# A vision-tower layer on one core: the drain's work in another order, and B and C kept in eight copies in HBM

## The chip, the cores and the metric

The kernel runs on one core of a Trainium2 chip. The metric is device time in microseconds of one execution. Before the change the median of three runs is 610.53 us.

## The reference, cut to what matters

A batch of 128 images is cut into 64 patches each; a token layer, a state-space layer with residual and a mixture of experts with residual follow. Cut to the lines that the change concerns:

```python
tokens = einsum('bpi,hi->bph', patches, W) + b          # 2352 inputs, 128 outputs, 8320 tokens with the class tokens
h = tokens * pos_embed
dt, Bm, Cm = split(hs @ hs_proj_w.T, [8, 16])            # 8 states
dA = exp(delta[..., None] * A); dBu = delta * B * u
x = dA_i * x + dBu_i; y = einsum('bdn,bn->bd', x, C_i)   # scan over 65 tokens
h = h + concat(v, y + u * D) @ out_proj_w.T
# top-1 of 6 experts, a block of 256 rows at a time
out = x + gate * (gelu(layernorm(x) @ w1[e]) @ w2[e])
```

## The kernel before, in words

**The main loop.** The 128 images are worked in G = 16 groups of 8. TensorE runs 19 tiles of the token matmul for group c (`tok_ktile`, L384) and puts the later stages of groups c-1 and c-3 between them: `front`, `variance`, `project` of c-1, `out_proj` and `rows` of c-3. x comes in six slots of three tiles (`load_slot`, L297 to L300, 768 KB each into all 128 partitions of `ring`) and a rest tile (`load_rem`, L295). A slot is loaded again as soon as TensorE has used it. All of this is issued from SP's queue, in the order written in the loop from L350 on: after slot 2 the store of B and C (`store_bc`), after slot 3 their spreading (`spread_bc`), then slots 4 and 5.

**B and C.** `project(k)` leaves B and C of 8 states for both halves of a group in 32 rows of 260 numbers. ScalarE copies them to `bcs` (L648). `store_bc(k)` (L302 to L306) writes them to the HBM tensor `bcd[k % 2]`, 32 rows of 1040 bytes. `spread_bc(k)` (L308 to L316) waits for that store, and reads 16 rows as one stretch of 16,640 bytes into each of 64 partitions of `bcr`, once for partitions 0 to 63 and once for 64 to 127. VectorE uses them in `inputs(k)` (L829) ahead of the scan (L886) and in `times_c(k)` (L834) behind it; `state_sum(k)` (L840, L844) adds over the states and writes `vu`, which `out_proj(k)` (L471) on TensorE waits for.

**The experts.** Tokens are routed in three batches of 32, 20 and 13 tiles of 128 tokens. For a batch VectorE runs `route_mask` (L946 to L964), `route_ranks` (L972), `route_gate` (L979 to L998), `route_slots` (L1003 to L1011) and `route_list` (L1018 to L1056), with `ranks` (L502) on TensorE between mask and ranks. POOL scatters the rows of the batch to `expert_scratch` (L1176), one indirect DMA a tile. SP waits for list and scatter in `batch_there(b)` (L320), which for the last batch also writes six blocks of padding (L325), and loads blocks of 256 rows (`load_rows`, L333) and expert weights (`load_weights`, L339 and L342). The batches hold 11, 10 and 17 blocks, 38 in all.

**A block** a goes through a pipeline of steps (`expert_step`, one on each engine): VectorE normalises the rows (`norm_rows`, L1067), TensorE transposes them (L512), does the up-projection of block a-1 (L521), the down-projection of block a-2 (L533) and transposes block a-3 back (L544); ScalarE copies and applies gelu (L697, L703, L710); VectorE adds gate and residual (`gated`, L1079); POOL stores two indirect DMAs (L1184). In VectorE's `expert_step(a)`, `gated(a)` comes first and then `norm_rows(a + 6)`. `xnr` holds 4 normalised blocks, `xs_sb` 14 blocks of rows, the weights 3 blocks.

**The drain.** Behind the main loop the last groups' scan, sums, projections and statistics are laced with the expert steps, in an order written out for each engine: TensorE from `front(G - 1)` on, ScalarE from `rstd(G - 1)` on, VectorE from `evacuate(G - 1)` on. The engines meet only through semaphores, so an instruction that waits holds everything behind it on its engine. On POOL the scatters of batches 0 and 1 come ahead of all stores; those of batch 2 are put behind the stores of blocks 10, 11 and 12.

Of the kernel before, what the change touches and what calls it, by code (L numbers as in the profile page):

```python
# [5 lines left out]
F32 = mybir.dt.float32  # L6
# [41 lines left out]
NXT = SURE[LAST]  # L48
NX = max(NXB)
NU, NW, NY, NN = 14, 3, 6, 4  # L50
EPS = 1e-5
GATE_EPS = 1e-9

# [20 lines left out]
def tower(nc, x_main, x_rem, w_main, w_rem, early, late, w1, w2, consts, out):  # L74
    ctx = ExitStack()
    with ctx:
# [3 lines left out]
        def sem(name):  # L80
            return ctx.enter_context(nc.semaphore(name))
# [80 lines left out]
        psZ, psB, psO, psR = ps[2:6]  # L162

        xsd = nc.dram_tensor("expert_scratch", [(E * RB + 1) * XR, RW], F32).ap()
        bcd = nc.dram_tensor("bc_scratch", [2, 32, FW], F32).ap()


        flat_ring = ring[:, :, :].rearrange("p a b -> p (a b)")
# [60 lines left out]
        s_zbc = sem("s_zbc")  # L229
        s_bc_out = sem("s_bc_out")  # L230
        s_bcw = sem("s_bcw")
        s_bcr = sem("s_bcr")
        s_zo = sem("s_zo")
        s_delta = sem("s_delta")
        s_dA = sem("s_dA")
# [51 lines left out]
        def _(sp):  # L287
# [14 lines left out]
            def store_bc(k):  # L302
                sp.wait_ge(s_bc_out, k + 1)
                if k >= 2:
                    sp.wait_ge(s_bcr, 32 * (k - 1))
                sp.dma_start(bcd[k % 2], bcs[:, :]).then_inc(s_bcw, 16)  # L306

            def spread_bc(k):  # L308
                sp.wait_ge(s_bcw, 16 * (k + 1))
                if k >= 2:  # L310
                    sp.wait_ge(s_dbu, k - 1)
                    sp.wait_ge(s_hc, k - 1)
                for half in range(2):
                    src = bcd[k % 2, 16 * half:16 * half + 16, :].rearrange("(o j) f -> o (j f)", o=1)
                    sp.dma_start(bcr[CH * half:CH * half + CH, k % 2, :],
                                 src.broadcast_to([CH, 2 * NS * FW])).then_inc(s_bcr, 16)  # L316

            blocks = xsd.rearrange("(n t p) d -> n p t d", t=2, p=128)

            def batch_there(b):  # L320
                sp.wait_ge(s_route, b + 1)
                if b == LAST:
                    for e in range(E):
                        row = sp.value_load(tail_of[0:1, e:e + 1], min_val=0, max_val=E * RB * XR - XR)
                        sp.dma_start(xsd[ds(row, XR), :].rearrange("(t p) d -> p t d", t=2), pad[:, :, :]).then_inc(s_pad, 16)  # L325
                    sp.wait_ge(s_pad, 16 * (E + 1))
                sp.wait_ge(s_scat[b], 16 * (BATCH[b][1] - BATCH[b][0]))

            def load_rows(a):
                if a >= NU:  # L330
                    sp.wait_ge(s_add[a % NU], 32 * (a // NU))
                i = sp.value_load(block_of[0:1, a:a + 1], min_val=0, max_val=DUMMY)
                sp.dma_start(xs_sb[:, a % NU, :, :], blocks[ds(i, 1)].rearrange("o p t d -> (o p) t d")).then_inc(s_xs[a % NU], 16)  # L333
# [35 lines left out]
                    for a in range(NW, NXB[0]):  # L369
                        load_rows(a)  # L370

            for a in range(NW, NXT):
                if a + 1 in BASE:
                    batch_there(BASE.index(a + 1))
                if NXB[0] <= a + 1 < NXT:
                    load_rows(a + 1)
                load_weights(a)

            for i in range(NU):
                sp.wait_ge(s_add[i], 32 * len(range(i, NXT, NU)))  # L380
# [2 lines left out]
        def _(pe):  # L383
# [91 lines left out]
            def rows(k):  # L475
                pe.wait_ge(s_h2, k + 1)
                for t in range(TT):
                    dst = (psR if t < 2 else psO)[:, (t % 2) * IW:(t % 2 + 1) * IW]
                    m = pe.matmul(dst, h2T[:, t * 128:t * 128 + 128], iw[:, :], start=True, stop=True)  # L479
                    if t % 2 == 1:  # L480
                        m.then_inc(s_tr, 1)
# [88 lines left out]
            project(G - 1)  # L570
            expert_step(0)
            ranks(1, G - 2)
            for a in range(1, 6):
                expert_step(a)
            out_proj(G - 2)
            expert_step(6)
            rows(G - 2)
            for a in range(7, 10):
                expert_step(a)
            out_proj(G - 1)  # L580
            expert_step(10)
            rows(G - 1)
            class_out()
            expert_step(11)
            class_row()
            for a in range(12, 14):
                expert_step(a)
            ranks(2, G)
            for a in range(14, NXT + 3):
                expert_step(a)  # L590

        @block.scalar
        def _(act):
# [147 lines left out]
            route_exp(1)  # L741
            decay(G - 1)
            gelu_tables()
            for a in range(0, 6):
                expert_step(a)
            class_columns(G - 2)
            expert_step(6)
            copy_rows(G - 2)
            for a in range(7, 10):
                expert_step(a)  # L750
            class_columns(G - 1)
            expert_step(10)
            copy_rows(G - 1)
            expert_step(11)
            act.wait_ge(s_tr, 2 * G + 1)
            nc.scalar.activation(hrow[:, NT - 1, 0:IW], psR[:, 0:IW], ACT.Copy).then_inc(s_hrow, 1)
            expert_step(12)
            log_exp_tables()
            route_rstd(2, G + 1)
            route_exp(2)  # L760
            gelu_tables()
            for a in range(13, NXT + 2):
                expert_step(a)

        @block.vector
        def _(dve):
# [58 lines left out]

            def inputs(k):
                dr()
                dve.wait_ge(s_bcr, 32 * (k + 1))
                nc.vector.tensor_tensor(by_state(dB[:, :]), du[:, :].rearrange("p (o f) -> p o f", o=1).broadcast_to([128, NS, FW]),  # L829
                                        by_state(bcr[:, k % 2, 0:NS * FW]), ALU.mult).then_inc(s_dbu, 1)  # L830

            def times_c(k):
                dr()
                nc.vector.tensor_tensor(dB[:, :], dB[:, :], bcr[:, k % 2, NS * FW:2 * NS * FW], ALU.mult).then_inc(s_hc, 1)  # L834
# [245 lines left out]
                                                       scalar=x[:, O_GA:O_GA + 1], in1=x[:, 0:D], op0=ALU.mult, op1=ALU.add)  # L1080
                i.then_inc(s_ys, 1)

            AHEAD = 6

            def expert_step(a):
                gated(a)
                norm_rows(a + AHEAD)

            for c in range(G):
                if live(c - 1):  # L1090
# [34 lines left out]
            softplus(G - 1)  # L1125
            norm_rows(0)
            norm_rows(1)
            scan(G - 2)
            norm_rows(2)
            route_ranks(1)  # L1130
            route_gate(1)
            norm_rows(3)
            route_slots(1)
            norm_rows(4)
            stats(G - 3)
            times_c(G - 2)
            norm_rows(5)
            expert_step(0)
            state_sum(G - 2)
            expert_step(1)  # L1140
            inputs(G - 1)
            expert_step(2)
            residual(G - 2)
            route_list(1)
            expert_step(3)
            scan(G - 1)
            expert_step(4)
            times_c(G - 1)
            expert_step(5)
            state_sum(G - 1)  # L1150
            stats(G - 2)
            expert_step(6)
            residual(G - 1)
            expert_step(7)
            class_residual()
            expert_step(8)
            stats(G - 1)
            class_stats()
            expert_step(9)
            route_mask(2)  # L1160
            expert_step(10)
            route_gate(2)
            expert_step(11)
            route_ranks(2)
            route_slots(2)
            expert_step(12)
            route_list(2)
            for a in range(13, NXT):
                expert_step(a)

# [92 lines left out]
```

## Time and profile before

| | us |
|---|---|
| median of three runs | 610.53 |
| lowest and highest | 610.46 and 614.75 |
| the profiled execution, its own time | 614.59 |
| its span in the profile | 612.7 |

The rows further down come from that one profiled execution. Times in them are microseconds from the start of its span, unless marked ns. An engine name with a q (SPq) is the queue of that engine, which issues DMAs. L12 is line 12 of the kernel. A releaser behind an arrow is what ended an idle time; PEclk is the granted clock of TensorE as a share of full speed.

### The profile page before, as it was taken

What the parts mean: (1) busy time and instruction counts of PE and PEld (TensorE: products, weight loads), DVE (VectorE), ACT (ScalarE), POOL (GpSimd) and SP (SyncE); (2) the same over time, 40 slices, a digit from 0 to 9 for tenths busy, and PEclk for the clock granted to TensorE, in tenths of its full rate; (3) what the DMA queues carried; (4) which work ended last, traced back from release to release, by engine and by line L of the source; (5) the groups of instructions that cost most, each with busy time, mean ns of one, the idle gap of its engine ahead of it and who ended that gap; (6) DMA issues with size and microseconds to landing.
All of it is one profiled execution on the core that took longest, in us unless ns stands there. A gap on an engine that the chain in (4) does not pass through costs nothing.

```text
span 612.7 us, 7179 instructions
## 1 busy us (share of the span) xinstructions
PE 543.9 (89%) x1961; PEld 305.9 (50%) x1961; DVE 389.6 (64%) x833; ACT 253.3 (41%) x495; POOL 159.2 (26%) x145
## 2 busy tenths in 40 slices
PE   6999989999999999999988999569949794999990
PEld 2443334434434434444433443248838683888880
DVE  1123877978978988999989888896943450222210
ACT  0144535535534534544444355544415442344440
POOL 0000000000000000000058870018873257555453
PEclk9999999999999999999999999659969798799996
DMA  8969999999999999999999996985544365677730
GB/s 334 391 215 212 331 285 273 353 275 271 351 269 292 336 254 310 347 248 309 334 246 344 318 294 200 248 176 159 163 123 135 106 193 141 209 207 200 198 106 0
DMA packets 47271, 149.41 MB, mean 244 GB/s; under 512 B 7072, under 2 KB 20051, under 8 KB 45184
## 3 DMA queue, kind: packets, MB, share of 16 engines
q1 hardware_dynamic: 41648, 138.36, 74.8%
q0 software_dynamic: 4512, 8.87, 4.3%
q10 hardware_dynamic: 1072, 1.73, 0.9%
q8 instruction: 16, 0.26, 0.2%
q14 instruction: 23, 0.19, 0.1%
HBM read 138.55 MB, written 11.10 MB: 244 GB/s over the span
## 4 chain that ended last, share of the span: by engine, by line
PE 41%; DMA 24%; DVE 12%; POOL 7%; issue 7%; DVEq 4%; SPq 1%; ACT 1%; ACTq 1%; POOLq 0%
PE ps L392 18%; DMA ring<-x_main 15%; PE ps_up L521 6%; PE ps L533 6%; POOL expert_scratch L1176 6%; DMA bc_scratch<-bcs 5%; DVEq L768 4%; DMA par<-late 2%; DVE dB L840 2%; POOL tokens_out L1184 2%; DVE dB L834 2%; PE ps L457 1%; PE ps L479 1%; DMA expert_scratch<-hrow,slot 1%; PE ps L456 1%
## 5 line engine op out<-in xcount | busy, mean ns | idle before, releaser
L392 PE MATMUL ps<-ring,wt 128*128 128x512 f32 x576 | 273.0, 610 | 11.7 <-DMA ring<-x_main 11.7
L1176 POOL DMA_INDIRECT expert_scratch<-hrow,slot x65 | 85.0, 1308 | 385.7 <-DVE slot L1011 366.8
L392 PEld LDWEIGHTS ps<-ring,wt 128*128 128x128 f32 x576 | 103.8, 191 | 138.9 <-issue 119.2
L1184 POOL DMA_INDIRECT tokens_out<-ys,ring x76 | 74.0, 973 | 58.2 <-DVE ys L1079 40.0
L521 PE MATMUL ps_up<-wt,ring 128*128 128x256 f32 x304 | 80.3, 412 | 2.7 <-ACT wt L697 1.9
L533 PE MATMUL ps<-ring 128*128 128x256 f32 x304 | 73.8, 387 | 0.3 <-ACT wt L710 0.3
L1067 DVE TENSOR_SCALAR wt<-ring 128x128 f32<-128x128 f32 x76 | 22.9, 362 | 80.3 <-DMA ring<-expert_scratch 80.3
L886 DVE TENSOR_TENSOR_SCAN dB<-dA,dB 128x2080 f32<-128x2080 f32 x16 | 71.9, 4492 | 1.5
L663 ACT ACTIVATE dA<-delta,acol 128x256 f32<-128x256 f32 x128 | 52.8, 495 | 33.0 <-DVE delta L898 33.0
L521 PEld LDWEIGHTS ps_up<-wt,ring 128*128 128x128 f32 x304 | 60.2, 209 | 11.2 <-issue 3.4
L533 PEld LDWEIGHTS ps<-ring 128*128 128x128 f32 x304 | 59.6, 196 | 9.2 <-issue 0.6
L703 ACT ACTIVATE ring<-ps_up 128x1024 f32<-128x1024 f32 x38 | 38.9, 1024 | 55.8 <-PE ps_up L521 55.8
L829 DVE TENSOR_TENSOR dB<-du,bcr 128x2080 f32<-128x2080 f32 x16 | 37.2, 2326 | 7.0 <-DMA bcr<-bc_scratch 6.1
L1079 DVE SCALAR_TENSOR_TENSOR ys<-ps,ring 128x128 f32<-128x128 f32 x76 | 22.9, 342 | 27.9 <-PE ps L544 27.9
L840 DVE TENSOR_TENSOR dB<-dB 128x1040 f32<-128x1040 f32 (+2 forms) x48 | 37.9, 791 | 4.2 <-issue 0.5
L834 DVE TENSOR_TENSOR dB<-dB,bcr 128x2080 f32<-128x2080 f32 x16 | 37.2, 2325 | 1.5
L855 DVE TENSOR_TENSOR vh<-ps_up,rs 128x256 f32<-128x256 f32 x32 | 12.0, 417 | 32.1 <-ACT rs L629 32.1
L627 ACT ACTIVATE rs<-ps_up,epsc 128x256 f32<-128x256 f32 x16 | 7.6, 474 | 57.6 <-PE ps_up L444 57.6
L471 PE MATMUL ps<-vu,par 64*128 64x256 f32 x128 | 20.0, 436 | 11.6 <-DVE vu L844 11.6
L870 DVE SCALAR_TENSOR_TENSOR cv<-vh,par,cv 128x260 f32<-128x260 f32 x64 | 28.4, 486 | 2.4
L635 ACT ACTIVATE vu<-cv 128x520 f32<-128x520 f32 x16 | 10.2, 637 | 40.7 <-DVE cv L870 40.7
L710 ACT ACTIVATE wt<-ps 128x256 f32<-128x256 f32 x38 | 14.6, 384 | 29.3 <-PE ps L533 29.3
(165 smaller groups left out, 499.6 us busy)
## 6 DMA issues: line engine op xcount, KB each, us to landing
ring<-x_main SPq DMA_DIRECT2D x96, 768.0 KB, 12.9
bcr<-bc_scratch SPq DMA_DIRECT2D x32, 1040.0 KB, 11.0
ring<-w SPq DMA_DIRECT2D x76, 256.0 KB, 3.1
ring<-expert_scratch SPq DMA_DIRECT2D x38, 138.0 KB, 2.8
ring_rem<-x_rem SPq DMA_DIRECT2D x16, 96.0 KB, 15.9
tokens_out<-ys,ring POOLq DMA_INDIRECT x76, 3.0
wt<-w_main ACTq DMA_DIRECT2D x6, 192.0 KB, 9.2
expert_scratch<-hrow,slot POOLq DMA_INDIRECT x65, 3.7
```

Of the source, the lines that this page charges most:

```text
L392: m = pe.matmul(psT[c % 2][:, :], wt[:, t, :], ring[:, t // SK, (t % SK) * CW:(t % SK + 1) * CW], start=(t == 0), stop=False)
L521: m = pe.matmul(ps_up[:, c * XR:c * XR + XR], w1e[:, b % NW, c * 128:c * 128 + 128], xe[:, b % 2, :], start=True, stop=True)
L533: m = pe.matmul(psDn[:, 0:XR], w2e[:, b % NW, c * 128:c * 128 + 128], hid[:, b % 2, c, :], start=(c == 0), stop=(c == 3))
L663: i = nc.scalar.activation(by_image(by_state(dA[:, k % 2, :])[:, n, :], L)[:, :, 1:L], by_image(delta[:, :], L)[:, :, 1:L], ACT.Exp, scale ...
L703: nc.scalar.activation(hid[:, b % 2, :, :], ps_up[:, :].rearrange("p (c f) -> p c f", c=4), ACT.Gelu).then_inc(s_hid, 1)
L829: nc.vector.tensor_tensor(by_state(dB[:, :]), du[:, :].rearrange("p (o f) -> p o f", o=1).broadcast_to([128, NS, FW]), by_state(bcr[:, k % ...
L834: nc.vector.tensor_tensor(dB[:, :], dB[:, :], bcr[:, k % 2, NS * FW:2 * NS * FW], ALU.mult).then_inc(s_hc, 1)
L840: nc.vector.tensor_tensor(dB[:, 0:w * FW], dB[:, 0:w * FW], dB[:, w * FW:2 * w * FW], ALU.add)
L870: i = nc.vector.scalar_tensor_tensor(out=dst, in0=src, scalar=w[:, tap:tap + 1], in1=dst, op0=ALU.mult, op1=ALU.add)
L886: nc.vector.tensor_tensor_scan(dB[:, :], dA[:, k % 2, :], dB[:, :], 0.0, ALU.mult, ALU.add).then_inc(s_scan, 1)
L1176: nc.gpsimd.indirect_dma_start(out=xsd, out_offset=bass.IndirectOffsetOnAxis(ap=slot[:, t:t + 1], axis=0), in_=hrow[:, t, :], in_offset=No ...
L1184: nc.gpsimd.indirect_dma_start(out=out.rearrange("b l d -> (b l) d"), out_offset=bass.IndirectOffsetOnAxis(ap=x[:, O_TK:O_TK + 1].bitcast( ...
```

## The change

The HBM tensor for B and C gets a dimension of NR = 8 copies. The store writes all eight from the one `bcs`; each half's spread reads copy r into its own eight partitions. The semaphore of the spread is split in two, one for each buffer. In the drain, VectorE's `expert_step(a)` normalises block a + 4 ahead of `gated(a)`; the slots of batch 1 are computed ahead of the scan of group 14; the list of batch 1 comes later; the sums, residuals and statistics of the last groups are laced with other blocks; mask, gate, ranks and slots of batch 2 come about one block earlier. TensorE and ScalarE are shifted to match by one step. SP waits for a batch only behind the weights of the batch before, loads three blocks of rows then, and keeps three ahead.

```diff
+NR = 8
-        bcd = nc.dram_tensor("bc_scratch", [2, 32, FW], F32).ap()
+        bcd = nc.dram_tensor("bc_scratch", [2, NR, 32, FW], F32).ap()
-        s_bcr = sem("s_bcr")
+        s_bcr = [sem(f"s_bcr{i}") for i in range(2)]
             def store_bc(k):
-                    sp.wait_ge(s_bcr, 32 * (k - 1))
-                sp.dma_start(bcd[k % 2], bcs[:, :]).then_inc(s_bcw, 16)
+                    sp.wait_ge(s_bcr[k % 2], 32 * (k // 2))
+                sp.dma_start(bcd[k % 2].rearrange("r p f -> p r f"),
+                             bcs[:, :].rearrange("p (o f) -> p o f", o=1).broadcast_to([32, NR, FW])).then_inc(s_bcw, 16)
             def spread_bc(k):
-                    src = bcd[k % 2, 16 * half:16 * half + 16, :].rearrange("(o j) f -> o (j f)", o=1)
+                    src = bcd[k % 2, :, 16 * half:16 * half + 16, :].rearrange("r (o j) f -> r o (j f)", o=1)
                     sp.dma_start(bcr[CH * half:CH * half + CH, k % 2, :],
-                                 src.broadcast_to([CH, 2 * NS * FW])).then_inc(s_bcr, 16)
+                                 src.broadcast_to([NR, CH // NR, 2 * NS * FW])).then_inc(s_bcr[k % 2], 16)
-            for a in range(NW, NXT):
-                if a + 1 in BASE:
-                    batch_there(BASE.index(a + 1))
-                if NXB[0] <= a + 1 < NXT:
-                    load_rows(a + 1)
-                load_weights(a)
+            for b in range(1, LAST + 2):
+                end = BASE[b] if b <= LAST else NXT
+                for a in range(max(BASE[b - 1], NW), end):
+                    if b > 1 and a + 3 < end:
+                        load_rows(a + 3)
+                    load_weights(a)
+                if b <= LAST:
+                    batch_there(b)
+                    for a in range(BASE[b], BASE[b] + 3):
+                        load_rows(a)
# TensorE
-            for a in range(1, 6):
+            for a in range(1, 5):
                 expert_step(a)
             out_proj(G - 2)
-            expert_step(6)
+            expert_step(5)
             rows(G - 2)
-            for a in range(7, 10):
+            for a in range(6, 9):
                 expert_step(a)
             out_proj(G - 1)
+            expert_step(9)
+            rows(G - 1)
             expert_step(10)
-            rows(G - 1)
             class_out()
             expert_step(11)
             class_row()
-            for a in range(12, 14):
-                expert_step(a)
+            expert_step(12)
             ranks(2, G)
-            for a in range(14, NXT + 3):
+            for a in range(13, NXT + 3):
                 expert_step(a)
# VectorE
-            AHEAD = 6
             def expert_step(a):
+                norm_rows(a + NN)
                 gated(a)
-                norm_rows(a + AHEAD)
```

VectorE's order behind `norm_rows(1)`, before and after (ES is `expert_step`):

```
before: scan 14, norm 2, ranks 1, gate 1, norm 3, slots 1, norm 4, stats 13, times_c 14, norm 5, ES 0, state_sum 14,
        ES 1, inputs 15, ES 2, residual 14, list 1, ES 3, scan 15, ES 4, times_c 15, ES 5, state_sum 15, stats 14,
        ES 6, residual 15, ES 7, class_residual, ES 8, stats 15, class_stats, ES 9, mask 2, ES 10, gate 2, ES 11,
        ranks 2, slots 2, ES 12, list 2, ES 13 ...
after:  ranks 1, gate 1, slots 1, scan 14, norm 2, norm 3, times_c 14, state_sum 14, ES 0, inputs 15, ES 1, scan 15,
        residual 14, ES 2, times_c 15, ES 3, state_sum 15, ES 4, stats 13, list 1, ES 5, stats 14, residual 15,
        ES 6, class_residual, ES 7, stats 15, ES 8, class_stats, mask 2, ES 9, gate 2, ES 10, ranks 2, slots 2,
        ES 11, list 2, ES 12 ...
```

ScalarE follows TensorE: `class_columns(G - 2)` behind step 4, `copy_rows(G - 2)` behind step 5, `class_columns(G - 1)` behind step 8, `copy_rows(G - 1)` behind step 9, and the tables, `route_rstd(2)` and `route_exp(2)` ahead of step 12 where they were behind it.

## Rows read from the trace of the kernel before

**Rows 1.** Windows of 25 us: length, busy us by engine, PEclk, DMA share, GB/s.
```profile
140.00:165.00 25.00, 25.00 (x78) 10.85 (x77) 21.58 (x37) 11.15 (x25) 0.00 (x0) 1.00 0.95 297
...
390.00:415.00 25.00, 15.35 (x43) 11.13 (x44) 21.97 (x63) 12.93 (x26) 2.84 (x3) 0.50 0.83 211
...
515.00:540.00 25.00, 18.46 (x80) 15.96 (x81) 5.70 (x20) 7.15 (x11) 15.26 (x17) 0.80 0.62 180
```

**Rows 2.** Windows of 2 us in the main loop, same columns.
```profile
116.00:118.00 2.00, 2.00 (x6) 0.83 (x5) 1.85 (x4) 0.94 (x3) 0.00 (x0) 1.00 1.03 424
...
124.00:126.00 2.00, 2.00 (x7) 0.90 (x6) 1.84 (x2) 0.00 (x0) 0.00 (x0) 1.00 0.99 208
126.00:128.00 2.00, 2.00 (x8) 0.65 (x7) 1.02 (x3) 0.38 (x1) 0.00 (x0) 1.00 0.90 191
...
142.00:144.00 2.00, 2.00 (x5) 0.52 (x4) 1.83 (x11) 1.83 (x5) 0.00 (x0) 1.00 0.62 257
```

**Rows 3.** DMA issues: queue, count, KB each, median us to landing.
```profile
bcr<-bc_scratch SPq DMA_DIRECT2D x32, 1040.0 KB, 11.0
...
expert_scratch<-pad SPq DMA_DIRECT2D x7, 138.0 KB, 4.4
bc_scratch<-bcs SPq DMA_DIRECT2D x16, 32.5 KB, 5.4
```

**Rows 4.** The chain of waits in the loop: start, us, what.
```profile
120.61 14.62 DMA ring<-x_main
```

**Rows 5.** Timeline of SP's queue in the loop: start, us of issue.
```profile
67.05 0.32 SPq L306 DMA_DIRECT2D bc_scratch<-bcs  x1
...
119.47 1.09 SPq L315 DMA_DIRECT2D bcr<-bc_scratch  x2
...
125.30 7.52 SPq L300 DMA_DIRECT2D ring<-x_main  x3
...
375.62 0.32 SPq L306 DMA_DIRECT2D bc_scratch<-bcs  x1
```

**Rows 6.** Waits over the span: us in total, times, longest.
```profile
SPq L315 <- DMA bc_scratch<-bcs: 63.8, 16, 5.6
...
PE ps L392 <- DMA ring<-x_main: 11.7, 7, 6.1
```

**Rows 7.** Timeline of VectorE in the drain: start, us, idle before.
```profile
401.86 4.49 DVE L886 TENSOR_TENSOR_SCAN dB<-dA,dB 128x2080 f32<-128x2080 f32 x1
...
411.10 0.18 DVE L1011 CAST slot<-gt 128x20 int32<-128x20 f32 x1
...
434.15 0.23 DVE L1056 TENSOR_SCALAR block_of<-tsum,taken 1x10 int32<-1x10 f32 x1
...
450.36 0.60 DVE L1067 TENSOR_SCALAR wt<-ring 128x128 f32<-128x128 f32 x2 [6.42 <-DMA ring<-expert_scratch]
...
493.46 0.18 DVE L1011 CAST slot<-gt 128x13 int32<-128x13 f32 x1
```

**Rows 8.** Timeline of TensorE in the drain.
```profile
454.19 2.08 PE L471 MATMUL ps<-vu,par 64*128 64x256 f32 x8 [8.53 <-DVE vu L844]
...
521.54 0.66 PE L544 MATMUL ps<-cst,wt 128*128 128x128 f32 x2 [9.47 <-DVE ys L1079]
...
528.78 1.89 PE L521 MATMUL ps_up<-wt,ring 128*128 128x256 f32 x8
...
532.68 1.89 PE L521 MATMUL ps_up<-wt,ring 128*128 128x256 f32 x8
```

**Rows 9.** Timeline of POOL in the drain.
```profile
514.44 0.96 POOL L1176 DMA_INDIRECT expert_scratch<-hrow,slot  x1 [0.30 <-issue]
```

**Rows 10.** Timeline of SP's queue in the drain.
```profile
448.08 0.40 SPq L333 DMA_DIRECT2D ring<-expert_scratch  x1
...
505.58 6.41 SPq L325 DMA_DIRECT2D expert_scratch<-pad  x6
...
518.02 0.40 SPq L333 DMA_DIRECT2D ring<-expert_scratch  x1
```

More of the change, by code:

```diff
@@ L743, in _ @@
             gelu_tables()
-            for a in range(0, 6):
+            for a in range(0, 5):
                 expert_step(a)
             class_columns(G - 2)
-            expert_step(6)
+            expert_step(5)
             copy_rows(G - 2)
-            for a in range(7, 10):
+            for a in range(6, 9):
                 expert_step(a)
             class_columns(G - 1)
+            expert_step(9)
+            copy_rows(G - 1)
             expert_step(10)
-            copy_rows(G - 1)
             expert_step(11)
@@ L761, in _ @@
             gelu_tables()
-            for a in range(13, NXT + 2):
+            for a in range(12, NXT + 2):
                 expert_step(a)
@@ L827, in inputs @@
                 dr()
-                dve.wait_ge(s_bcr, 32 * (k + 1))
+                dve.wait_ge(s_bcr[k % 2], 32 * (k // 2 + 1))
                 nc.vector.tensor_tensor(by_state(dB[:, :]), du[:, :].rearrange("p (o f) -> p o f", o=1).broadcast_to([128, NS, FW]),
@@ L1127, in _ @@
             norm_rows(1)
+            route_ranks(1)
+            route_gate(1)
+            route_slots(1)
             scan(G - 2)
             norm_rows(2)
-            route_ranks(1)
-            route_gate(1)
             norm_rows(3)
-            route_slots(1)
-            norm_rows(4)
-            stats(G - 3)
[L1136 to L1143, printed above, removed]
+            times_c(G - 2)
+            state_sum(G - 2)
+            expert_step(0)
+            inputs(G - 1)
+            expert_step(1)
+            scan(G - 1)
+            residual(G - 2)
+            expert_step(2)
+            times_c(G - 1)
+            expert_step(3)
+            state_sum(G - 1)
+            expert_step(4)
+            stats(G - 3)
             route_list(1)
[L1145 to L1148, printed above, removed]
             expert_step(5)
-            state_sum(G - 1)
             stats(G - 2)
+            residual(G - 1)
             expert_step(6)
-            residual(G - 1)
+            class_residual()
             expert_step(7)
-            class_residual()
+            stats(G - 1)
             expert_step(8)
-            stats(G - 1)
             class_stats()
+            route_mask(2)
             expert_step(9)
-            route_mask(2)
+            route_gate(2)
             expert_step(10)
-            route_gate(2)
-            expert_step(11)
             route_ranks(2)
             route_slots(2)
+            expert_step(11)
+            route_list(2)
             expert_step(12)
-            route_list(2)
             for a in range(13, NXT):
```

1 line of the change is left out of this document (removed).

## The prediction

> **What bounds the kernel now.** I read the windows of 25 us first. The main loop (16 groups, up to about 388 us) has TensorE busy 25.00 of 25 us and the DMA engines at 0.95 together; the drain behind it has gaps on TensorE, 15.35 and 18.46 us busy with a granted clock of 0.50 and 0.80 [rows 1]. So I treat the two halves of the change apart.
>
> In the loop I opened the DMA further, in windows of 2 us [rows 2]. With x loads alone the queue moves 424 GB/s; I use 415 for a whole slot. While B and C are spread over `bcr` the engines are nearly as busy (0.90 to 0.99) and move only 191 to 208 GB/s. Spread over 16 engines that is 26 GB/s each for x and about 12.5 for the spread. A spread is 2 x 1040 KB = 2.13 MB [rows 3], so at 200 GB/s it takes 10.6 us. The chain agrees: an x slot issued right behind it lands 14.62 us later [rows 4], that is the spread, two slots of 768 KB at 415 GB/s (3.8 us), and a small rest.
>
> DMA work of one period: six slots of 786 KB (11.4 us at 415), the rest tile (0.25), the spread (10.6), the store (33 KB, about 0.1): 22.3 us. Around the store's landing the engines go partly empty (share 0.62 in the 2 us at 142 us, 0.8 us) [rows 2]. Together 23.1 us. The 13 periods between the store issues at 67.05 and 375.62 us take 23.74 us on average [rows 5], those with routing of a batch in them included. TensorE and the DMA engines are thus nearly level: TensorE is without a gap at 140 us [rows 1], and yet it waits for `ring<-x_main` 11.7 us in all, in 7 waits, 6.1 of them one early wait [rows 6]. I read the slack of the x slot behind the spread as a few tenths of a microsecond. Whatever adds DMA time to a period adds it to the run.
>
> **Drain, the part that gains.** In the old order VectorE blocks in `norm_rows(11)` for the second batch's rows for 6.42 us with `state_sum(15)` queued behind it [rows 7], and TensorE waits 8.53 us for that sum's `vu` [rows 8]. Everything that ends in the last batch hangs there: output projection, rows, class row, mask, ranks, slots. The last slots come at 493.46 us [rows 7]; POOL's last scatter starts at 514.44 [rows 9], SP loads the first rows at 518.02 [rows 10], TensorE restarts at 521.54 after 9.47 us of idling, and its blocks then run 3.9 us apart (528.78 to 532.68) [rows 8].
>
> The new order, walked on VectorE from 401 us with the same durations:
> - `route_ranks`, `route_gate`, `route_slots` of batch 1 (3.7 us of work) stand ahead of the 4.49 us scan [rows 7] and need `ranks(1)` on TensorE, which follows the first transposes: slots at 407 instead of 411.1 us [rows 7], 4 us earlier. The scatter of 20 tiles takes 33 us as now: done near 440, landed near 444.
> - The scan, both norms, `times_c`, `state_sum` and five expert steps plus `stats` lie ahead of `route_list(1)` now. From 403.2 us: routing 3.7, two scans 9.0, two norms 1.2, two `times_c` and one `inputs` 7.0, two sums 6.1, a residual 0.8, five expert steps 5.8, statistics 1.3, the list 4.5, drains between them 0.2: 39.6 us, and some 4 us of waits for the first gated blocks. That puts the list at 447 instead of 434 us [rows 7]. So batch 1 is there at 447.3 against 448.08 (SP's first row load of it) [rows 10]: nothing gained there, the 4 us are eaten by the later list.
> - But `state_sum(15)` is done at 440 instead of 454, so the second output projection, its rows and the class row no longer sit behind batch 1. I get the class statistics near 464 (474), mask done at 468 (480), the last slots at 475 to 476 (493.5). `norm_rows` runs four ahead and before `gated`, so no gated block stands behind missing rows except at the next batch.
> - POOL must finish store(10) first: scatters from 477, with stores 11 and 12 between, land near 501 (517).
> - SP now issues `load_weights(20)` ahead of `batch_there(2)`. Its second half waits for the down-projection of block 17, in TensorE's step 19; with steps from 473.7 us at 3.9 us this is 497. Then six pad writes at about 1.07 us of issue each (6.41 us) [rows 10] and a landing of the last one of 2 to 4.4 us [rows 3], so rows at 507 to 508.5, and TensorE restarts at 509.5 to 511. Late next is thus SP, no longer the scatter.
>
> Gain of the drain: 521.5 minus 510.5, **11 us**. At best SP does not bind and batch 2 meets TensorE at 504: 17 us. At worst the later `route_list(1)` and a clock drop to 0.50 behind the small gaps take most of it: 3 us.
>
> **B and C in eight copies.** The store grows from 32 to 256 rows of 1040 B, 266 KB. At the x rate this is 0.65 us, at the spread's rate 1.3 us; less the slack I count **0.5 us** a period (0 to 1.2). It sits on the path: SP waits for it (63.8 us in 16 waits) [rows 6] with two x slots queued behind.
>
> The spread itself has two readings in the rows. Its speed may be set by the reading of one 16.6 KB stretch by all engines, or by its writing to 64 partitions at a time where x writes to 128. Copies cure only the first: then 2.13 MB at 415 GB/s, 5.1 us. I hold to the second, because exactly half the partitions go at exactly half the rate. The Trainium skill, SBUF — State Buffer, "Door 1: The DMA port swizzle", says that 64 partitions starting at 0 reach only half of the DMA ports and go no faster than 32; by that rule copies leave the spread at its 10.6 us, and the trace's 200 against 415 GB/s agrees.
>
> The pattern of the read changes too: the outermost dimension of the source counts 8 copies, where it counted 64 partitions. If engines are dealt by that dimension, eight of sixteen carry the spread. Nothing in the rows shows such a transfer, so I bound it: at x's rate per engine (26 GB/s) eight engines need 10.2 us, level with now; at the spread's rate per engine (12.5) 21 us. I take 10.2, as it is nearest to the row of now. The Trainium skill, DMA: Bandwidth & Descriptors, "Rules for kernel authors", says that an outermost dimension under 16, such as a leading dimension of copies, confines a DMA to that many engines; no transfer of before shows it.
>
> Eight engines at the same total are not free, however. The other eight run straight on to the x slots queued behind. Slot loads issued 5.8 us after the spread (125.30 against 119.47) [rows 5] then write while the spread's second half (from 5.1 to 10.2 us) writes, and where they meet in the same 64 partitions each takes half. One slot of 1.9 us and 1.1 us of the next fall there: 0 to 3 us a period, I take **2 us**. An x slot is complete only when the slower eight have landed.
>
> **Sum.** 13 periods x (0.5 + 2) = +32 us, drain -11: +21 us. The profiled execution took 614.59 us (span 612.7 and 1.9 around it), so 635.6 on its scale; the median of the runs shown is 610.53, and I give **631.5** on that one.
>
> **Rivals.**
> 1. The copies cost only their store: the eight engines do not meet the others, or sixteen still work. 13 x 0.5 = +6.5, -11: **606**. For it: the total per spread is unchanged. Against: the queue has no slack to hide any meeting.
> 2. The copies cure the reads (this ends on the other side): spread 5.1 us, DMA work 17 of 23.7 us, and the x waits go, 11.7 us less some 4 at the start, -8, with -11: **591.5**. It decides if the 2 us stretches behind a spread's issue show well above 300 GB/s. Against: half the partitions, half the rate.
> 3. Eight engines that stay at 12.5 GB/s, because pairs of them write to the same partitions' path in step as all do now: spread 21 us, a period longer by 10.5 + 0.5: 13 x 11 = +143, -11: **742**. For it: 12.5 per engine is what every spread row shows. Against: with half the engines there is half the demand.
> 4. The order does not deliver: the list of batch 1 at 447 and the pads hold the drain where it was: drain 0, loop as in rival 1: **617**. For it: two of its waits (list, pads) were ends of chains I only walked. Against: `state_sum(15)` is 14 us earlier whatever the list does.
>
> **Chances.** Forecast 0.40 (own range 618 to 650), rival 1 0.28, rival 2 0.10, rival 3 0.15, rival 4 0.07. The range 592 to 670 leaves out rival 3 and half of rival 2. About 1% is what a measurement of this kernel tells from no change. Faster by over 1% (under 604.4): rival 2 and 0.12 of rival 1, 0.22. Within 1% (to 616.6): 0.16 of rival 1 and half of rival 4, 0.20. Slower: forecast, rival 3 and the rest of rival 4, 0.58.
>
> **What would show it.** Loop right: periods of 25 to 26 us between store issues, TensorE waits on `ring<-x_main` of some 30 us, DMA share down to about 0.75, since eight engines rest, with 190 to 210 GB/s in the spread's stretches. Share near 1.0 at 200 GB/s would mean sixteen engines (rival 1), 400 GB/s rival 2, 100 GB/s rival 3. Drain right: last slots near 476 us plus the loop's shift, TensorE's last gap ending 11 us earlier relative to the loop's end, with SP in the pad writes, not in the scatter wait, before it. The prediction is wrong if the periods stay at 23.7 us, or if the distance from the last loop matmul to the end does not shrink by 3 to 17 us.

## The result, and the profile after

The changed kernel takes **809.32 us** (median of four runs, 806.55 to 810.24) against 611.0 us (four runs) for the kernel before on the same chip: 1.322 times as long, 95% interval 1.316 to 1.328. The forecast was 631.5 with a range to 670. The profiled execution shown here took 806.55 us, its span is 804.6.

I read it in the order of the prediction. The waits over the span (us in total, times, longest):

```profile
DVE dB L837 <- DMA bcr<-bc_scratch: 176.1, 16, 13.8
PEld ps L400 <- DMA ring<-x_main: 174.1, 14, 14.9
PE ps L400 <- DMA ring<-x_main: 168.8, 15, 14.0
```

TensorE waits 168.8 us for x where it waited 11.7 [rows 6], once in nearly every period, and VectorE waits as long for B and C. The DMA issues (KB each, median us to landing):

```profile
ring<-x_main SPq DMA_DIRECT2D x96, 768.0 KB, 24.9
...
bc_scratch<-bcs SPq DMA_DIRECT2D x16, 260.0 KB, 3.9
```

The store of eight copies lands in 3.9 us and isn't late. SP's timeline in the loop (start, us of issue):

```profile
81.17 0.34 SPq L308 DMA_DIRECT2D bc_scratch<-bcs  x1
...
158.53 1.23 SPq L318 DMA_DIRECT2D bcr<-bc_scratch  x2
159.80 0.92 SPq L302 DMA_DIRECT2D ring<-x_main  x2
...
165.94 7.52 SPq L302 DMA_DIRECT2D ring<-x_main  x3
...
376.94 0.33 SPq L308 DMA_DIRECT2D bc_scratch<-bcs  x1
```

Eight periods lie between the first and the last of these rows: (376.94 - 81.17) / 8 = 36.97 us a period, against 23.74 [rows 5]. Now the chain of waits (start, us, what), in which nearly every period has a row like the first:

```profile
159.80 26.66 DMA ring<-x_main
...
563.62 24.18 DMA bcr<-bc_scratch
587.83 2.32 DVE dB L837
```

The x slot behind the spread lands 26.66 us after its issue, where it took 14.62 [rows 4]: 12.0 us of the 13.2 by which the period grew. The last but one spread has no x loads behind it, only blocks of rows and expert weights, and still takes 24.18 us. The windows of 2 us show how the DMA engines work in both places (columns as in [rows 1]):

```profile
160.00:162.00 2.00, 2.00 (x6) 0.76 (x6) 0.86 (x3) 1.64 (x5) 0.00 (x0) 1.00 0.34 100
...
168.00:170.00 2.00, 2.00 (x6) 0.68 (x4) 0.68 (x2) 1.65 (x4) 0.00 (x0) 1.00 1.04 218
...
174.00:176.00 2.00, 1.68 (x4) 0.38 (x2) 0.00 (x0) 0.69 (x1) 0.00 (x0) 1.00 0.96 139
...
180.00:182.00 2.00, 0.00 (x0) 0.00 (x0) 0.00 (x0) 0.00 (x0) 0.00 (x0) 0.50 0.99 140
...
188.00:190.00 2.00, 2.00 (x4) 0.67 (x4) 2.00 (x1) 0.00 (x0) 0.00 (x0) 0.50 0.50 204
...
578.00:580.00 2.00, 2.00 (x9) 1.37 (x8) 0.00 (x0) 1.39 (x3) 0.00 (x0) 0.50 0.44 100
```

Look at the last two columns together. From 188 to 190 us the share is 0.50 at 204 GB/s: half of the sixteen engines work, at 25.5 GB/s each. I read these as the ones that carried the spread, catching up on their part of the x slots, while the other half has nothing left. At 578 us, in the spread without x behind it, the share is 0.44 at 100 GB/s: about seven engines' worth of time (0.44 x 16) at 14 GB/s each. So half the engines carry the spread, each at about half of its speed. And from 162 to 184 us all are busy and move only 139 to 239 GB/s, since the other half is in its x slots at the same time; the slow end of it, 139 to 173, fills the windows from 170 to 184.

TensorE pays once more: from 176 to 186 us it does nothing, its granted clock falls to 0.50 (1.2 GHz), and it stays there until about 192. The 576 x matmuls average 645 ns where the profile before has 610, which is 20 us in sum.

### The profile page after: what moved, and what is told of

The parts are those of the page before. It is cut to its first block, busy times and chain, and to the rows that moved or that the text cites. A ratio compares the mean times of both kernels' runs of the same rounds, so it can differ in the third digit from the quotient of the medians.

```text
span 804.6 us, 7179 instructions
## 1 busy us (share of the span) xinstructions
PE 571.4 (71%) x1961; PEld 312.0 (39%) x1961; DVE 391.1 (49%) x833; ACT 253.6 (32%) x495; POOL 157.2 (20%) x145
## 4 chain that ended last, share of the span: by engine, by line
DMA 59%; PE 29%; DVE 2%; SPq 2%; issue 2%; ACT 2%; DVEq 1%; ACTq 1%; POOL 0%; POOLq 0%
DMA ring<-x_main 47%; PE ps L400 9%; PE ps_up L529 7%; PE ps L541 6%; DMA bc_scratch<-bcs 5%; DMA bcr<-bc_scratch 3%; DMA ring<-w 2%; PE ps L465 2%; PE ps L464 2%; DMA par<-late 2%; SPq L318 1%; PE ps L520 1%; PE ps L552 1%; PE ps L487 1%; DVEq L776 1%
## 5 line engine op out<-in xcount | busy, mean ns | idle before, releaser
L400 PE MATMUL ps<-ring,wt 128*128 128x512 f32 x576 | 293.3, 645 | 168.8 <-DMA ring<-x_main 168.8
L400 PEld LDWEIGHTS ps<-ring,wt 128*128 128x128 f32 x576 | 109.3, 203 | 299.7 <-DMA ring<-x_main 174.1
L1180 POOL DMA_INDIRECT expert_scratch<-hrow,slot x65 | 83.0, 1277 | 571.5 <-DVE slot L1019 552.3
L656 ACT ACTIVATE bcs<-ps 32x260 f32<-32x260 f32 x16 | 6.0, 376 | 231.2 <-PE ps L465 231.2
L520 PE MATMUL ps<-cst,wt 128*128 128x128 f32 x76 | 16.0, 295 | 31.4 <-DVE wt L1075 31.4
L705 ACT ACTIVATE wt<-ps,par 128x256 f32<-128x256 f32 x38 | 17.9, 473 | 22.5 <-PE ps L520 21.2
```

Source lines behind the costliest of these rows:

```text
L400: m = pe.matmul(psT[c % 2][:, :], wt[:, t, :], ring[:, t // SK, (t % SK) * CW:(t % SK + 1) * CW], start=(t == 0), stop=False)
L1180: nc.gpsimd.indirect_dma_start(out=xsd, out_offset=bass.IndirectOffsetOnAxis(ap=slot[:, t:t + 1], axis=0), in_=hrow[:, t, :], in_offset=No ...
```

## The experiments

Eleven kernels ran. Those that are compared closest, the first four, ran on one chip in one go, where the kernel before had a median of 612.71. Copies alone, sixteen copies and quarters with the upper half first were executed twice each, the others four to ten times.

**Drain alone.** The changed kernel with one copy: the drain's order and the split semaphore are kept.

```diff
-        bcd = nc.dram_tensor("bc_scratch", [2, NR, 32, FW], F32).ap()
+        bcd = nc.dram_tensor("bc_scratch", [2, 32, FW], F32).ap()
-                sp.dma_start(bcd[k % 2].rearrange("r p f -> p r f"), ...)
+                sp.dma_start(bcd[k % 2], bcs[:, :]).then_inc(s_bcw, 16)
...
-                    src = bcd[k % 2, :, 16 * half:16 * half + 16, :].rearrange("r (o j) f -> r o (j f)", o=1)
+                    src = bcd[k % 2, 16 * half:16 * half + 16, :].rearrange("(o j) f -> o (j f)", o=1)
-                                 src.broadcast_to([NR, CH // NR, 2 * NS * FW]))
+                                 src.broadcast_to([CH, 2 * NS * FW]))
```

> The drain's new order alone: one copy of B and C, read as in the kernel before; the spread's semaphore stays split in two. My walk of the drain gives 11 us less than before: about 600 us (594 to 608), with the rows of the last batch loaded behind the pad writes of SP. Rival: the new order is part of the loss (from the last loop matmul to the end the changed kernel takes 238 us, the kernel before 232): 611 to 617 us.

605.24 us, ratio 0.989 (0.986 to 0.993). VectorE, SP and TensorE in its drain:

```profile
449.13 0.22 DVE L1063 TENSOR_SCALAR block_of<-tsum,taken 1x10 int32<-1x10 f32 x1
...
477.69 0.17 DVE L1018 CAST slot<-gt 128x13 int32<-128x13 f32 x1
```
```profile
501.18 6.71 SPq L327 DMA_DIRECT2D expert_scratch<-pad  x6
510.38 3.95 SPq L335 DMA_DIRECT2D ring<-expert_scratch  x4
```
```profile
382.65 1.12 PE L407 MATMUL ps<-ring_rem,wt_rem 48*128 48x512 f32 x2
...
513.26 0.69 PE L519 MATMUL ps<-cst,wt 128*128 128x128 f32 x2 [9.26 <-DVE wt L1074]
```

The last x matmul of the loop starts at 382.65 here; in the profile before the same row is

```profile
380.31 1.12 PE L400 MATMUL ps<-ring_rem,wt_rem 48*128 48x512 f32 x2
```

From there to the end of the span it was 612.7 - 380.31 = 232.4 us, and is 603.5 - 382.65 = 220.9: the drain is 11.5 us shorter. The loop came out 2.3 us longer in this execution.

**Copies alone.** The drain of before, with the eight copies and the split semaphore; against the changed kernel, on each engine as here on TensorE:

```diff
-            for a in range(1, 5):
+            for a in range(1, 6):
                 expert_step(a)
             out_proj(G - 2)
-            expert_step(5)
+            expert_step(6)
```

> Eight copies and their reading alone, in the kernel before with its old drain. Theory (the whole loss is in how the copies are read): the loop's periods at 36 to 37 us as in the changed kernel, 810 to 825 us. Rival (old and new drain differ in how they bear a late spread, and share the loss): well under 800 us.

814.39 us, ratio 1.331 (1.324 to 1.338). The whole loss is in the copies. The drain's order takes 5 us off on top of them, though the two intervals overlap.

**Eight copies stored, one read.** Only the store is left of the change in the loop.

```diff
-                    src = bcd[k % 2, :, 16 * half:16 * half + 16, :].rearrange("r (o j) f -> r o (j f)", o=1)
-                                 src.broadcast_to([NR, CH // NR, 2 * NS * FW]))
+                    src = bcd[k % 2, 0, 16 * half:16 * half + 16, :].rearrange("(o j) f -> o (j f)", o=1)
+                                 src.broadcast_to([CH, 2 * NS * FW]))
```

> The changed kernel, with all eight copies still stored, but both halves read copy 0 with 64 partitions as the outermost count. Theory (sixteen engines carry the spread again, only the store is left): periods of about 24 us, e1 plus 0.5 us in each of 13 periods, about 607 us (600 to 615). Rival (the copies' own traffic, 266 KB in rows of 1040 bytes, slows the queue): periods over 30 us, over 700 us.

612.32 us, ratio 0.999 (0.996 to 1.001), 7.1 us over the drain alone. So storing 260 KB in place of 32.5 costs 7 us over the run. The other 197 us of the change are in how the copies are read.

**Quarters.** The changed kernel with the spread cut into four transfers of 32 partitions. Still eight copies, but each goes to four partitions at a time.

```diff
-                for half in range(2):
+                for part in range(4):
+                    half = part // 2
-                    sp.dma_start(bcr[CH * half:CH * half + CH, k % 2, :],
-                                 src.broadcast_to([NR, CH // NR, 2 * NS * FW]))
+                    sp.dma_start(bcr[32 * part:32 * part + 32, k % 2, :],
+                                 src.broadcast_to([NR, 32 // NR, 2 * NS * FW]))
```

> The changed kernel, but a spread in four transfers of 32 partitions in place of two of 64. The source still counts eight copies outermost, so eight engines should carry it, each now with four neighbouring partitions of one transfer in place of eight. Theory (eight engines at full speed are enough, and the loss is that pairs of them, 32 partitions apart, write to the same part of SBUF at a time): a spread of 10 to 13 us in place of 24, about 630 us (610 to 660). Rival (eight engines get 12.5 GB/s each whatever they write to, or eight copies are slow to read): as the changed kernel, 780 us and more.

686.67 us, ratio 1.120 (1.113 to 1.127), above the expected range. The execution profiled was its longest, 699.12 us; the other three took 682.45 to 689.98, with a median of 683.36. In windows of 2 us, the start of one spread and its later part:

```profile
200.00:202.00 2.00, 2.00 (x11) 0.97 (x11) 1.91 (x2) 0.60 (x1) 0.00 (x0) 1.00 0.49 200
...
204.00:206.00 2.00, 2.00 (x9) 0.88 (x8) 0.23 (x1) 1.20 (x4) 0.00 (x0) 1.00 1.06 317
206.00:208.00 2.00, 2.00 (x11) 0.98 (x10) 1.83 (x6) 1.08 (x1) 0.00 (x0) 1.00 1.04 221
...
210.00:212.00 2.00, 2.00 (x5) 0.59 (x4) 0.00 (x0) 1.15 (x1) 0.00 (x0) 1.00 0.91 192
```

The first row is the one to set beside 578 us of the changed kernel: again half the engines, but at 200 GB/s, 25.5 each in place of 14. Nothing differs but how the spread is cut, and with it which partitions go together; the eight copies are read as before, so reading them is not what is slow. That is worth 809.3 - 686.7 = 123 us. What stays against the store alone is 686.7 - 612.3 = 74 us (126 and 71 with the median of the three shorter executions), and the later rows show it: from 206 to 214 us all engines are busy and move 192 to 229.

In the changed kernel copy r goes to partitions 8r to 8r + 7 of a half, so copies r and r + 4 are written to partitions 32 apart. The Trainium skill, SBUF — State Buffer, "Door 1: The DMA port swizzle", says that partitions 32 apart share a DMA port; by that, and if each copy has an engine of its own, two engines stand at each port in the changed kernel and one in quarters, which agrees with 14 against 25.5 GB/s. No view here shows which engine writes which partition, so the pairing stays an inference from the rates.

**Sixteen copies.** The changed kernel with one number changed.

```diff
-NR = 8
+NR = 16
```

> The changed kernel with 16 copies in place of 8, each read by four partitions of a half. Theory (engines are dealt along the outermost count, so 16 engines carry the spread again): a spread of 10.6 us, periods of 24 to 25 us, e3 plus a store of 532 KB in place of 266, 612 to 625 us. Rival (many copies or rows read apart are slow in themselves): slower than the 809 us of eight copies.

623.27 us, ratio 1.019 (1.014 to 1.024). The spread's issues:

```profile
bcr<-bc_scratch SPq DMA_DIRECT2D x32, 1040.0 KB, 10.2
```

Each transfer lands in 10.2 us, where it took 11.0 before [rows 3]. With sixteen copies the loss is gone, but for some 11 us against the store of eight (612.32), which I put down to a store of 520 KB. A slice is four partitions wide here, as in quarters, which has a count of 8 in four transfers and lost 74 us: it is the count of the outermost dimension that takes the engines away. The Trainium skill, DMA: Bandwidth & Descriptors, "Rules for kernel authors", says that an outermost dimension of fewer than 16 confines a DMA to at most that many engines, and the shares of 0.44 to 0.50 above agree with it.

**One read to 128 partitions.** The drain alone, with a single transfer of half 0's B and C to all 128 partitions; the channels of the second half are computed with the wrong images' B and C.

```diff
-                for half in range(2):
-                    src = bcd[k % 2, 16 * half:16 * half + 16, :].rearrange("(o j) f -> o (j f)", o=1)
-                    sp.dma_start(bcr[CH * half:CH * half + CH, k % 2, :],
-                                 src.broadcast_to([CH, 2 * NS * FW])).then_inc(s_bcr[k % 2], 16)
+                src = bcd[k % 2, 0:16, :].rearrange("(o j) f -> o (j f)", o=1)
+                sp.dma_start(bcr[:, k % 2, :], src.broadcast_to([128, 2 * NS * FW])).then_inc(s_bcr[k % 2], 16)
```

> e1 with one transfer that reads B and C of the first half's images into all 128 partitions, in place of two transfers of 64: the second half of the channels computes with the wrong images' B and C, the bytes moved are the same, and all sixteen engines read one stretch of 16.6 KB. Theory (the partitions written to set the rate): 2.13 MB at about 415 GB/s, a spread of 5 to 6 us, TensorE's waits on x gone, 590 to 600 us. Rival (reading one stretch by all engines sets the rate, which is what copies were to cure): 200 GB/s as in e1, 605 us.

599.6 us, ratio 0.979 (0.975 to 0.984). Right behind an issue of it at 137.22 us:

```profile
138.00:140.00 2.00, 2.00 (x6) 0.76 (x4) 1.68 (x5) 0.37 (x2) 0.00 (x0) 1.00 1.02 384
140.00:142.00 2.00, 2.00 (x5) 0.59 (x4) 1.75 (x10) 2.00 (x6) 0.00 (x0) 1.00 0.92 385
142.00:144.00 2.00, 2.00 (x6) 0.76 (x4) 1.91 (x2) 1.00 (x3) 0.00 (x0) 1.00 0.72 300
144.00:146.00 2.00, 2.00 (x11) 0.97 (x11) 1.91 (x2) 0.60 (x1) 0.00 (x0) 1.00 0.82 350
```

An x slot was issued 1.1 us ahead of the spread, and the four rows together move 2.84 MB: that slot of 0.79, mostly in the first row, and nearly the whole spread of 2.13 in the other three. So all sixteen engines read the same 16.6 KB at 300 to 385 GB/s, some 345 on average, against 191 to 208 before [rows 2]. Reading one stretch was never what held the spread at 200; copies had nothing to cure.

**Sixteen slices to 128 partitions.** Eight copies of each half, written by two stores of 16 rows and read in one transfer whose outermost dimension counts 16, each slice to eight neighbouring partitions.

```diff
+                src = bcd[k % 2].rearrange("h r (o j) f -> (h r) o (j f)", o=1)
+                sp.dma_start(bcr[:, k % 2, :], src.broadcast_to([2 * NR, CH // NR, 2 * NS * FW])).then_inc(s_bcr[k % 2], 16)
```

> The changed kernel with B and C stored as 16 stretches in a row (eight copies for each half, in two stores), and one transfer that reads stretch r into partitions 8r to 8r+7, all 128 at once, on sixteen engines; everything is computed. Theory (each engine gets eight neighbouring partitions, and engines four apart write to the same part of SBUF at a time, so only half of it is written at once): 200 GB/s, a spread of 10 to 11 us, about e3's 612 us (606 to 622). Rival (a transfer into 128 partitions goes at 415 GB/s however it is dealt): 5 to 6 us, 595 to 603 us.

613.96 us, ratio 1.006 (1.003 to 1.009). Issued at 122.11 us:

```profile
126.00:128.00 2.00, 2.00 (x8) 0.87 (x5) 1.77 (x2) 0.00 (x0) 0.00 (x0) 1.00 1.05 216
128.00:130.00 2.00, 2.00 (x8) 0.69 (x7) 1.09 (x3) 0.31 (x1) 0.00 (x0) 1.00 0.99 225
130.00:132.00 2.00, 2.00 (x8) 0.88 (x8) 1.16 (x4) 1.92 (x4) 0.00 (x0) 1.00 0.98 200
```

Sixteen engines, all 128 partitions, and still 200 to 225 GB/s. So it isn't enough that a transfer names all partitions; with eight neighbouring partitions to a slice the rate is about half of x's here too, as it is about half in the changed kernel against quarters.

**Pads early.** The drain alone, with SP's six pad writes issued ahead of the weights of block 19, the second last of batch 1, and not behind those of block 20.

```diff
+                    if b == LAST and a == end - 2:
+                        pads()
```

> e1 with SP's six pad writes ahead of the weights of block 19 in place of behind those of block 20. Theory (in e1 SP starts them at 501 us and loads the last batch's first rows at 510, while the scatter's last tile starts at 500): they are issued from about 491 to 498, the rows are loaded at 503 to 504, and the run is 5 to 8 us shorter than e1: 597 to 600 us. Rival (the late weights of blocks 19 and 20 hold TensorE instead): e1's 605 us or more.

599.27 us, ratio 0.981 (0.976 to 0.987), the fastest kernel here that computes the whole layer. SP and TensorE:

```profile
492.86 6.19 SPq L326 DMA_DIRECT2D expert_scratch<-pad  x6
...
504.75 4.04 SPq L338 DMA_DIRECT2D ring<-expert_scratch  x4
```
```profile
503.27 3.68 PE L533 MATMUL ps_up<-wt,ring 128*128 128x256 f32 x8 [3.58 <-DMA ring<-w]
```

The rows come 5.6 us earlier than in the drain alone, 1.5 of them since the loop ends earlier in this execution. TensorE's gap of 9.26 us is down to 3.58, and what ends it is the weight load that now stands behind the pads.

**Quarters, upper half first.** The quarters kernel in another order.

```diff
-                for part in range(4):
+                for part in (2, 3, 0, 1):
```

> e4 with its four transfers in the order 64 to 95, 96 to 127, 0 to 31, 32 to 63. Theory (the eight engines are slowed only while they write to partitions 64 to 127, where the x slots of the other eight are written too): now the first half of a spread is the slow one while x slots 4 and 5 are on the other eight, and the second half runs at full speed; the windows of 2 us show about 200 to 230 GB/s at share 1.0 early and 300 to 420 late, the spread takes 13 to 15 us in place of 15.6, the run 665 to 687 us. Rival (whichever half comes second is slow, or the halves are alike): the same picture in time as e4, 687 us or more.

633.69 us, ratio 1.036 (1.029 to 1.042): 53 us gone, 50 against the three shorter executions of quarters, and far more than expected. Around a spread issued at 176.10:

```profile
178.00:180.00 2.00, 2.00 (x11) 0.71 (x11) 1.91 (x2) 0.60 (x1) 0.00 (x0) 1.00 0.41 166
...
182.00:184.00 2.00, 2.00 (x8) 0.69 (x7) 0.46 (x1) 0.67 (x2) 0.00 (x0) 1.00 0.99 223
184.00:186.00 2.00, 2.00 (x11) 0.88 (x9) 1.50 (x5) 1.61 (x3) 0.00 (x0) 1.00 0.98 282
186.00:188.00 2.00, 2.00 (x7) 0.92 (x6) 1.93 (x6) 0.24 (x1) 0.00 (x0) 1.00 1.03 364
188.00:190.00 2.00, 2.00 (x6) 0.90 (x5) 0.39 (x2) 1.68 (x2) 0.00 (x0) 1.00 0.95 392
```

The first row again has 25 GB/s for each busy engine (166 / (0.41 x 16)). The slow stretch is short and now comes first; the lower half runs with x at 364 to 392 GB/s. So in quarters the slowness follows partitions 64 to 127, and only while x is being written beside them. The Trainium skill, DMA: Bandwidth & Descriptors, "The descriptor swizzle", says that in a transfer to 128 partitions engines 8 to 15 write partitions 64 to 127; the two orders agree with it, if the spread is on the lower eight engines.

**SP in the order of before.** The drain alone, with SP's loop of before.

```diff
-            for b in range(1, LAST + 2):
...
+            for a in range(NW, NXT):
+                if a + 1 in BASE:
+                    batch_there(BASE.index(a + 1))
+                if NXB[0] <= a + 1 < NXT:
+                    load_rows(a + 1)
+                load_weights(a)
```

> e1 with SP's order of the kernel before (a batch is waited for ahead of the last weights of the batch before, rows one block ahead of the weights). Theory (the gain of the drain is VectorE's order, and SP's new order costs 5 us of it, since the pads wait behind the weights of block 20): pads from about 494 us, rows at 503 to 505, 597 to 602 us. Rival (rows three blocks ahead are needed for the gain): at or above e1's 605 us.

605.06 us, ratio 0.989 (0.985 to 0.994): the same as the drain alone, not the 597 to 602 expected. SP's queue, and a piece of the chain of waits:

```profile
495.93 6.73 SPq L327 DMA_DIRECT2D expert_scratch<-pad  x6
...
507.18 0.40 SPq L335 DMA_DIRECT2D ring<-expert_scratch  x1
```
```profile
502.28 4.17 DMA expert_scratch<-pad
```

The pads do start 5.3 us earlier, but the last of them lands 4.17 us after its issue, where it took 2.13 in the drain alone, so the rows come only 3.2 us earlier (507.18 against 510.38), 0.9 of that from a shorter loop. In the medians nothing of it is left, and what takes the rest back stays open. SP's new order neither gains nor costs over the run, and SP waits last for the pads in both.

**The changed kernel, upper half first.** The same swap in the changed kernel's spread.

```diff
-                for half in range(2):
+                for half in (1, 0):
```

> The changed kernel with the upper half's transfer (partitions 64 to 127) ahead of the lower's, nothing else: still two transfers of 64 partitions, eight engines. Theory (two costs that add up: pairs of engines on one path, 1.31 us a packet whatever the order; and the other eight engines' x in partitions 64 to 127, met only by the part of the upper half that is still under way when slots 4 and 5 come): in quarters the same swap took 53 us off, 4.1 us a period; here the upper half takes 10.5 us instead of 6, so slots 4 and 5 still meet its end, and I expect 30 to 50 us less than 809: 760 to 780 us, period 33 to 34. Rival (within a pair, only the pair's rate counts and x is hidden behind it): unchanged, 800 to 815. Rival (the meeting is all and pairs cost little): near 690.

805.87 us, ratio 1.313 (1.306 to 1.319), not the 760 to 780 expected. Around a spread issued at 160.20, with three x slots issued from 166.95:

```profile
168.00:170.00 2.00, 2.00 (x8) 0.69 (x7) 0.74 (x2) 0.67 (x2) 0.00 (x0) 1.00 0.95 140
...
172.00:174.00 2.00, 2.00 (x7) 0.92 (x6) 1.93 (x6) 0.25 (x1) 0.00 (x0) 1.00 0.94 134
...
176.00:178.00 2.00, 0.69 (x2) 0.00 (x0) 0.00 (x0) 0.00 (x0) 0.00 (x0) 1.00 1.05 206
178.00:180.00 2.00, 0.00 (x0) 0.00 (x0) 0.00 (x0) 0.00 (x0) 0.00 (x0) 0.88 1.07 223
```

The two stretches have changed places, 134 to 157 GB/s from 166 to 174 us and 206 to 223 from 176 to 180, and the sum is the same. My reading, argued and not tested by a run of its own: at half the speed each half lasts some 12 us (24.18 / 2), so the upper half meets the x slots in either order, still under way when it comes first, and with them still under way when it comes second. In quarters it is nearly over when the three slots come. The order would then help only a half that is short enough.

## Why the prediction was wrong

**What bounds the loop: right.** That any DMA time added to a period adds to the run was so: 12.0 us more on the chain's x slot made 13.2 us more a period. Taken the other way, the one read to 128 partitions saved only 5.6 us of the run, since the waits on x were small [rows 6].

**Drain: right, but for one step.** Predicted against the drain alone, taking off its 2.3 us longer loop: the list of batch 1 at 447 against 446.8, the last slots at 475 to 476 against 475.4, rows at 507 to 508.5 against 508.1, TensorE's restart at 509.5 to 511 against 511.0, and 11 us gained against 11.5. The step that missed cost nothing: the first rows of batch 1 were put at 447.3, and SP issues them at 452.8 (455.15 in the trace), as it stands in the second half of block 10's weights (453.99), which now come ahead of the batch; no engine waits for them. The medians show less, 7.5 us (612.71 to 605.24). The profile before is of an execution that took 614.59, above its median, and the two loops differ by 2.3; which part of the difference is chance stays open. That SP's pad writes are late next was right, and pads early shows their price: 6.0 us (605.24 to 599.27, on two chips; 4.7 by the ratios, 0.0077 x 611). In the changed kernel the drain is longer than before, 804.6 - 565.82 = 238.8 us from the last x matmul, because the last two spreads run in it: behind the one of 24.18 us, issued 2.9 us ahead of that matmul, TensorE is idle for 14.43 us.

```profile
565.82 1.12 PE L408 MATMUL ps<-ring_rem,wt_rem 48*128 48x512 f32 x2
...
596.11 0.69 PE L520 MATMUL ps<-cst,wt 128*128 128x128 f32 x2 [14.43 <-DVE wt L1075]
```

**The store: right.** 13 x 0.5 = 6.5 us predicted, 7.1 measured.

**Reads or destinations: right.** I held that the destinations set the spread's rate, and that copies cure nothing: one read to 128 partitions went at 300 to 385 GB/s.

**Eight engines: right** that the outermost dimension deals them (sixteen copies), **wrong in their speed, and this is the step that failed.** I bounded the spread on eight engines at 10.2 us (26 GB/s each, x's rate) and 21 us (12.5 each, the spread's own), and took 10.2 "as it is nearest to the row of now". The whole spread takes 24.18 us in the chain where x doesn't follow it. At the 100 GB/s of the window at 578 us its 2.13 MB take 21 us, the bound that I set aside; the other 3 I put down, without a run for it, to the rows and weights behind it. Being near to the duration of now was no reason: it supposes that each engine doubles its speed, and the only rows that show an engine in a spread [rows 2] have it at 12.5. Rival 3 had the mechanism, pairs on one path, and a chance of only 0.15; the range was cut below it. Its 742 us fell short as well: it had nothing for the meeting with x and counted 13 periods. Quarters shows that the bound of 26 GB/s could be reached, but only with partitions that do not pair.

**The meeting with x: right in kind, far too small.** I counted 2 us a period, 0 to 3. With eight engines at full speed (quarters) it and the uneven load cost 74 us, some 5 a period over 15 periods, of which 53 (50 by the shorter executions) go when the upper half runs first. I had let one slot and part of the next meet the upper half; the x slots are issued 1.3 us behind the spread and in a row of three after it, and all engines have to finish their part of a slot. Nor did the DMA share in the spread's stretch fall to 0.75, as I wrote: the other eight engines are busy with x meanwhile, and a share near 1.0 at 140 to 200 GB/s, which I would have read as sixteen engines on the spread, was eight and eight.

**The sum.** From the drain alone to the changed kernel: 7.1 the store, 74.4 eight engines at full speed beside x, 122.6 the pairs: 605.2 + 204.1 = 809.3. It closes by construction, as each term is a difference of two medians; with 683.4 for quarters the last two are 71 and 126. I had also charged the loss to 13 periods, the count between the store issues of [rows 5]. The last x matmul came 565.82 - 380.31 = 185.5 us later, about 14 times the 13.2 by which a period grew, and the drain took another 238.8 - 220.9 = 17.9 us more than in the drain alone. Within the 122.6 the runs don't tell the pairs by themselves from the longer meeting that they cause, and the 20 us of slower matmuls at granted clock 0.50 are spread over these terms.

## What to carry to other kernels

Before a DMA's access pattern is changed, count the outermost dimension (8 left half the engines out here, 16 did not) and write down which partitions each slice goes to: eight neighbouring ones per slice ran at about half the rate of four. Bound an unseen transfer by the rate per engine of the nearest row, not by its total time, and keep the slow end in the range. When a queue carries loads behind such a transfer, the engines that it leaves out run ahead into them and slow it down, and every load is complete only when the slowest engine has done its part; read share and GB/s of short windows together to see it.

## What the hardware showed that I had not expected

- Eight engines in one transfer move 100 GB/s (share 0.44) or 200 (share 0.49), by whether eight or four neighbouring partitions belong to one slice. Sixteen slices of eight partitions stay at 200 to 225 even over all 128 partitions.
- One 16.6 KB stretch of HBM read by all sixteen engines into 128 partitions goes at 300 to 385 GB/s.
- Two halves of one spread can differ by which comes first: the order is worth some 50 us in quarters and 3.5 us (809.32 to 805.87, with ratios whose intervals overlap) in the changed kernel.
